# Two feed-forward layers over four batches: another order of work

### What is the reference?

```
wg = _dequant(w_gate, x.dtype)
wu = _dequant(w_up, x.dtype)
wd = _dequant(w_down, x.dtype)
gate = jnp.einsum('bsd,hd->bsh', x, wg)
up = jnp.einsum('bsd,hd->bsh', x, wu)
h = jax.nn.silu(gate) * up
return jnp.einsum('bsh,dh->bsd', h, wd)
```

### What was edited?

`ffn` is written anew, with the arithmetic, the tiles, the banks and the number of semaphores as they were. `batches` and `one_ahead` go, and every batch is straight code.

- Buffers: xT, h, the SiLU and the up copy have two each (indexed by batch for xT and h, by running j for the others). SiLU number i waits for product i - 1, no longer for product i.
- TensorE: for each batch gate and up of j = 0, then one half of the previous batch's down (four row tiles, one PSUM bank), gate and up of j = 1, the other half, the transposes of the next batch, gate and up of j = 2. The last batch's down stands behind all of it. Each half of down, of the transposes and of the copies to xT has its own semaphore step.
- ACT: the copies to xT of the next batch stand between j = 1 and j = 2.
- DVE: the norm of b + 2 is split. Statistics stand behind product (b, 1), the normed tiles behind product (b, 2), and the residual of b - 1 between the two, ahead of product (b, 2).
- The `alone` instructions of the norm are not in the new function.

The removed lines of `ffn` are those printed above; here they stand as "...":

```diff
@@ -219,76 +201,147 @@
 
     c, HC = core, 3
     with ExitStack() as ctx:
...
+        sb = lambda n, shape: core.sb(f"{name}_{n}", shape, F32, ctx)
+        stats, mv, rstd = sb("stats", [P, TPB, 6]), sb("mv", [P, TPB, 2]), sb("rstd", [P, TPB])
+        xn, xT = sb("xn", [P, TPB, D]), sb("xT", [P, 2, L])
+        h, sil, up = sb("h", [P, 2, HC, L]), sb("silu", [P, 2, L]), sb("up", [P, 2, L])
     prev = core.prev
...
+    S = lambda n: core.sem(f"{name}_{n}")
+    s_stats, s_mv, s_eps, s_rstd, s_xn = S("stats_done"), S("meanvar_ready"), S("eps_added"), S("rstd_ready"), S("normed")
+    s_tp, s_xT = S("transposed"), S("xT_ready")
+    s_gate, s_up, s_sil, s_upc = S("gate_ready"), S("up_ready"), S("silu_ready"), S("up_copied")
+    s_h, s_y, s_x = S("hidden_ready"), S("down_ready"), S("residual_ready")
+    XB, GB, UB, YB = 0, 2, 4, 6
+
+    def wide(bank):
+        return c.ps[:, bank:bank + 2, :].rearrange("p a n -> p (a n)")
+
+    def xb(b):
+        return c.x[:, b * TPB:(b + 1) * TPB, :].rearrange("p t d -> p (t d)")
 
     def tensor(e):
         e.wait_ge(*prev)
         e.wait_ge(s_w, n_w)
...
+
+        def transposes(b):
+            for k in range(2):
+                e.wait_ge(s_xn, b * TPB + 4 * (k + 1))
+                wait(e, s_xT, 2 * (b - 1) + k + 1)
+                for t in range(4):
+                    ins = e.transpose(c.ps[:, XB + k, t * P:(t + 1) * P], xn[:, 4 * k + t, :], c.ident[:, :])
+                ins.then_inc(s_tp, 1)
+
+        def gate_up(b, j):
+            if j == 0:
+                e.wait_ge(s_xT, 2 * (b + 1))
+            for w, bank, s_free, s_out in ((wg, GB, s_sil, s_gate), (wu, UB, s_upc, s_up)):
+                wait(e, s_free, HC * b + j)
                 for k in range(2):
...
+                    ins = e.matmul(c.ps[:, bank + k, :], w[:, j * P:(j + 1) * P], xT[:, b % 2, k * 512:(k + 1) * 512], start=True, stop=True)
+                ins.then_inc(s_out, 1)
+
+        def down(b, k):
             e.wait_ge(s_h, HC * (b + 1))
             wait(e, s_x, b)
...
+            for t in range(4):
                 for j in range(HC):
...
+                    T = slice((4 * k + t) * P, (4 * k + t + 1) * P)
+                    ins = e.matmul(c.ps[:, YB + k, t * P:(t + 1) * P], h[:, b % 2, j, T], wd[:, j, :], start=(j == 0), stop=(j == HC - 1))
+            ins.then_inc(s_y, 1)
+
+        transposes(0)
+        for b in range(B):
+            gate_up(b, 0)
+            if b:
+                down(b - 1, 0)
+            gate_up(b, 1)
+            if b:
+                down(b - 1, 1)
+            if b + 1 < B:
+                transposes(b + 1)
+            gate_up(b, 2)
+        down(B - 1, 0)
+        down(B - 1, 1)
 
     def scalar(e):
         e.wait_ge(*prev)
...
+
+        def turned(b):
+            wait(e, s_up, HC * (b - 1))
+            for k in range(2):
+                e.wait_ge(s_tp, 2 * b + k + 1)
+                e.activation(xT[:, b % 2, k * 512:(k + 1) * 512], c.ps[:, XB + k, :], ACT.Copy).then_inc(s_xT, 1)
+
+        def hidden_parts(b, j):
+            i = HC * b + j
+            e.wait_ge(s_gate, i + 1)
+            wait(e, s_h, i - 1)
+            e.activation(sil[:, i % 2, :], wide(GB), ACT.Silu, scale=scale).then_inc(s_sil, 1)
+            e.wait_ge(s_up, i + 1)
+            e.activation(up[:, i % 2, :], wide(UB), ACT.Copy, scale=scale).then_inc(s_upc, 1)
+
+        turned(0)
+        for b in range(B):
+            hidden_parts(b, 0)
+            hidden_parts(b, 1)
+            if b + 1 < B:
+                turned(b + 1)
+            hidden_parts(b, 2)
 
     def vector(e):
         e.wait_ge(*prev)
 
...
+        def norm(b):
+            for t in range(TPB):
+                e.bn_stats(stats[:, t, :], c.x[:, b * TPB + t, :]).then_inc(s_stats, 1)
+            e.wait_ge(s_stats, (b + 1) * TPB)
+            wait(e, s_rstd, b)
+            wait(e, s_xn, b * TPB)
+            for t in range(TPB):
+                e.bn_aggr(mv[:, t, :], stats[:, t, :]).then_inc(s_mv, 1)
+
+        def normed(b):
+            e.wait_ge(s_rstd, b + 1)
+            e.wait_ge(s_mv, (b + 1) * TPB)
+            wait(e, s_tp, 2 * b)
+            for t in range(TPB):
+                e.tensor_scalar(xn[:, t, :], c.x[:, b * TPB + t, :], mv[:, t, 0:1], rstd[:, t:t + 1], ALU.subtract, ALU.mult).then_inc(s_xn, 1)
+
+        def hidden(b, j):
+            i = HC * b + j
+            e.wait_ge(s_sil, i + 1)
+            e.wait_ge(s_upc, i + 1)
+            wait(e, s_y, 2 * (b - 1))
+            e.tensor_tensor(h[:, b % 2, j, :], sil[:, i % 2, :], up[:, i % 2, :], ALU.mult).then_inc(s_h, 1)
+
+        def residual(b):
+            e.wait_ge(s_y, 2 * (b + 1))
+            e.scalar_tensor_tensor(out=xb(b), in0=wide(YB), scalar=scale, in1=xb(b), op0=ALU.mult, op1=ALU.add).then_inc(s_x, 1)
+
+        norm(0)
+        normed(0)
+        norm(1)
+        normed(1)
+        for b in range(B):
+            hidden(b, 0)
+            hidden(b, 1)
+            if b + 2 < B:
+                norm(b + 2)
+            if b:
+                residual(b - 1)
+            hidden(b, 2)
+            if b + 2 < B:
+                normed(b + 2)
+        residual(B - 1)
 
     def gpsimd(e):
         e.wait_ge(*prev)
...
+        for b in range(B):
+            e.wait_ge(s_mv, (b + 1) * TPB)
+            wait(e, s_xn, b * TPB)
+            e.tensor_scalar(rstd[:, :], mv[:, :, 1], 1e-5, None, ALU.add).then_inc(s_eps, 1)
+            e.wait_ge(s_eps, b + 1)
+            e.tensor_tensor(rstd[:, :], rstd[:, :], c.neghalf[:, :], ALU.pow).then_inc(s_rstd, 1)
 
     core.add("tensor", tensor)
     core.add("scalar", scalar)
```

More of the change, by code:

```diff
@@ L42, in alone @@
     e.sem_inc(core.s_alone, 1)
[L45 to L60, removed]
 class Chain:
@@ L238, in tensor @@
         e.wait_ge(s_w, n_w)
[L239 to L243, removed]
-                for k in range(2):
[L245 to L250, removed]
+        def transposes(b):
[5 more added lines that the diff above has]
+                ins.then_inc(s_tp, 1)
@@ L252, in tensor @@
             wait(e, s_x, b)
-            for t in range(TPB):
+            for t in range(4):
                 for j in range(HC):
-                    m = e.matmul(c.ps[:, YB[t // 4], (t % 4) * P:(t % 4 + 1) * P], h[:, j, t * P:(t + 1) * P],
-                                 wd[:, j, :], start=(j == 0), stop=(j == HC - 1))
-            m.then_inc(s_y, 1)
+                    T = slice((4 * k + t) * P, (4 * k + t + 1) * P)
+                    ins = e.matmul(c.ps[:, YB + k, t * P:(t + 1) * P], h[:, b % 2, j, T], wd[:, j, :], start=(j == 0), stop=(j == HC - 1))
@@ L271, in vector @@
     def vector(e):
         e.wait_ge(*prev)
[L274 to L284, removed]
@@ L286, in vector @@
-        one_ahead(e, lambda b: norm.vector(e, b), hidden_and_residual)
+        def norm(b):
[12 more added lines that the diff above has]
+                e.tensor_scalar(xn[:, t, :], c.x[:, b * TPB + t, :], mv[:, t, 0:1], rstd[:, t:t + 1], ALU.subtract, ALU.mult).then_inc(s_xn, 1)
@@ L288, in gpsimd @@
+        norm(1)
[11 more added lines that the diff above has]
+        residual(B - 1)
     def gpsimd(e):
         e.wait_ge(*prev)
-        for b in batches(e):
-            norm.gpsimd(e, b)
+        for b in range(B):
[4 more added lines that the diff above has]
+            e.tensor_tensor(rstd[:, :], rstd[:, :], c.neghalf[:, :], ALU.pow).then_inc(s_rstd, 1)
```

### What did one profiled run look like?

The page is one execution under the profiler, slowest core; times in us unless marked ns, Lnnn a source line. Parts: engine busy times, 40 slices in busy tenths (PEclk is TensorE's granted clock), DMA queues, the critical chain, the costliest instruction groups (busy, mean ns, idle before and its releaser), DMA issues.

```text
span 4845.5 us, 92928 instructions
## 1 busy us (share of the span) xinstructions
PE 3972.9 (82%) x37240; PEld 1659.8 (34%) x37240; DVE 3183.2 (66%) x4646; ACT 2805.1 (58%) x5448; POOL 1147.4 (24%) x1376
## 2 busy tenths in 40 slices
PE   4888867877788768873998989888999999898982
PEld 2334344343344435551223232323222222233232
DVE  4777524444443367744987868677789999787832
ACT  2677622323212245430877778677889888777771
POOL 3221011010100103332222616162212122242413
PEclk7999988798886877865999999999999999999996
DMA  2222001001100000002113222222111111314112
GB/s 79 59 59 55 14 16 23 22 2 22 23 1 1 0 8 1 1 1 63 42 32 96 64 77 65 71 70 60 41 22 48 48 35 29 91 42 110 50 52 92
DMA packets 141118, 204.34 MB, mean 42 GB/s; under 512 B 51906, under 2 KB 88770, under 8 KB 140436
## 3 DMA queue, kind: packets, MB, share of 16 engines
q1 hardware_dynamic: 123924, 137.97, 11.5%
q0 software_dynamic: 16768, 60.49, 4.3%
HBM read 123.34 MB, written 64.68 MB: 39 GB/s over the span
## 4 chain that ended last, share of the span: by engine, by line
PE 54%; DVE 21%; ACT 7%; issue 6%; POOL 6%; DMA 4%; SPq 2%; POOLq 0%; DVEq 0%; ACTq 0%
PE ps L1117 11%; DVE stream_max_pieces L1317 8%; PE ps L1090 7%; PE ps L1102 5%; PE ps L545 3%; PE ps L1887 3%; PE ps L1203 2%; PE ps L504 2%; PE ps L1211 2%; PE ps L2578 1%; PE ps L255 1%; PE ps L1964 1%; PE ps L1963 1%; PE ps L1956 1%; ACT stream_probs L1229 1%
## 5 line engine op out<-in xcount | busy, mean ns | idle before, releaser
L1317 DVE TENSOR_REDUCE stream_max_pieces<-ps 128x2 f32<-128x1024 f32 x1536 | 1795.5, 1216 | 384.2 <-PE ps L1102 376.7
L1229 ACT ACTIVATE stream_probs<-ps 128x512 f32<-128x512 f32 x3072 | 1654.4, 600 | 335.5 <-PE ps L1090 313.3
L1117 PE MATMUL ps<-stream_probs,stream_v 128*16 128x256 f32 x12288 | 989.7, 395 | 31.7 <-issue 30.3
L1102 PE MATMUL ps<-stream_k_stack,stream_q_stack 48*128 48x512 bf16 x3072 | 661.9, 396 | 107.5 <-DVE stream_max_pieces L1317 75.2
L1090 PE MATMUL ps<-stream_q_stack,stream_k_stack 51*128 51x512 bf16 x3072 | 680.7, 396 | 24.5 <-ACT stream_probs L1229 8.2
L684 DVE TENSOR_REDUCE alibi_max_pieces<-ps 128x2 f32<-128x1024 f32 (+3 forms) x384 | 355.4, 952 | 140.2 <-PE ps L529 130.8
L625 ACT ACTIVATE alibi_probs<-ps 128x512 f32<-128x512 f32 (+3 forms) x768 | 333.8, 492 | 175.6 <-PE ps L510 142.0
L1117 PEld LDWEIGHTS ps<-stream_probs,stream_v 128*16 128x16 f32 x12288 | 203.8, 94 | 672.5 <-issue 390.0
L1090 PEld LDWEIGHTS ps<-stream_q_stack,stream_k_stack 51*128 51x128 bf16 x3072 | 181.9, 93 | 675.4 <-ACT stream_probs L1229 501.4
L309 POOL CAST stream_negmax_parts<-stream_negmax_t 128x32 bf16<-128x32 f32 x96 | 20.4, 212 | 1084.5 <-DVE stream_negmax_t L1306 1071.9
L1835 PE MATMUL ps<-delta_w_delta,ident 128*128 128x512 f32 x400 | 217.5, 676 | 63.0 <-DVE delta_branch_means L2209 28.3
(11 more groups left out here) (443 smaller groups left out, 5596.6 us busy)
## 6 DMA issues: line engine op xcount, KB each, us to landing
stream_q_terms_dram<-stream_q_parts SPq DMA_DIRECT2D x72, 256.0 KB
stream_k_terms_dram<-stream_k_parts SPq DMA_DIRECT2D x72, 256.0 KB
stream_q_stack<-stream_q_terms_dram SPq DMA_DIRECT2D x96, 192.0 KB
stream_k_stack<-stream_k_terms_dram SPq DMA_DIRECT2D x96, 192.0 KB
delta_v_shifted<-delta_v_padded SPq DMA_DIRECT2D x64, 158.0 KB, 3.5
alibi_q_terms_dram<-alibi_q_parts SPq DMA_DIRECT2D x24, 256.0 KB
alibi_k_terms_dram<-alibi_k_parts SPq DMA_DIRECT2D x24, 256.0 KB
alibi_q_stack<-alibi_q_terms_dram SPq DMA_DIRECT2D x32, 192.0 KB
```

The lines of the kernel that those rows point to most:

```text
L1102: ins = e.matmul(c.ps[:, mbank(key) + r, :], qs[R, buf, pair, qt * P:(qt + 1) * P], ks[R, buf, pair, kh * 512:kh * 512 + 512], start=True, ...
L1117: ins = e.matmul(c.ps[32 * j:32 * j + 16, 7, Q], v[:, b % 2, kt, GH * g + j, :], pr[:, (u + j // 2) % RP, j % 2, Q], start=(n == 0 and k = ...
L1229: e.activation(pr[:, u % RP, r, :], c.ps[:, ebank(key), :], ACT.Exp, scale=SCALE).then_inc(s_ed, 1)
L1317: e.tensor_reduce(mx[:, j % 2, kh, 4 * pair + qt % 4, :], c.ps[:, mbank(key):mbank(key) + 2, :], AXX, ALU.max).then_inc(s_md, 1)
```

### How long did it take before?

| | us |
|---|---|
| median of 3 runs | 4833.11 |
| lowest and highest run | 4823.82, 4839.2 |
| the profiled execution's own time | 4847.35 |
| its span, first to last instruction | 4845.5 |
| TensorE busy | 3972.9 (82%) |
| DVE busy | 3183.2 (66%) |
| ACT busy | 2805.1 (58%) |
| GpSimd busy | 1147.4 (24%) |
| mean granted TensorE clock | 0.878 of 2.4 GHz |

### What happened to the run time?

New time over old: 0.989, so faster.

The changed kernel takes 4780.65 us as the median of 9 runs, the kernel before 4833.11 us as the median of 9 runs beside them (4805.07 to 4851.2). The ratio is 0.989, with a 95% interval from 0.9868 to 0.9912. Faster by 52 us; forecast were 45 us, 4788.0, in a range of 4772 to 4806.

A forecast was written before the change was run, and what follows sets the result against it. TensorE was taken to bound the feed-forward layers, with 7.4 us of each 23.9 us pass lost to stops, tails and half clock. Gains of 23.2 and 21.9 us, together 45.1, from the median 4833.1 gave 4788.0 us, range 4772 to 4806.

The forecast's parts named there:

- The stream: TensorE's work between fill and tail: dense at full clock, 16.5 us a pass instead of 23.9, 66.0 us a layer.
- The rivals that would have left stops or the half clock in it: Half clock stays in interleaved down phases: 4797.4 us, 7%; first down half still waits in every batch: 4802.6 us, 5%.
- the one with a tail at every change between groups: Rival: every TensorE group change shows its 0.26 us tail, 10.4 us a layer, total 4808.8 us; chance 5%.
- The slower one (0.50 throughout): Rival: clock stays at 0.50 through the denser stream, adding 66 us a layer, total 4920 us; chance 3%.
- The cause of the half clock: TensorE's stops, not the down products, bring the half clock in down phases, costing 1.56 us a batch.
- The abstract rule of the Trainium skill that the prediction names: How long TensorE must stand still before the half clock returns; every stop of the loop pass is shorter than that.
- The cover: Ahead of the first down half: the 2.44 us chain stands beside the next batch's 3.44 us gate/up 0, margin 1.0.
- Fill: Layer start: transposes and xT copies go in halves, so the first gate starts earlier, saving 1.5 us a layer.
- Cold start: First gate and up groups run slow, as before: 2.9 us more in the first layer, 1.8 in the second.
- Tail: Last batch: uncovered stop 2.44 us, half clock in down 0.8 (half of 1.56), residual 1.3, per layer.
- Straight code: Writing the batch loops out costs 0; bounds nothing and 5 us a layer.
- The check by passes: Cross-check of a layer's gain: 23.9 − 16.5 = 7.4 us a pass, times three, plus 1.5, agrees with 23.

The follow-up runs named there:

- experiment 1: Kernel before, with two extra 512-column matmuls filling TensorE's stop ahead of each batch's down products; median 4823.69 us, ratio 0.9985.
- experiment 5: Changed kernel, with the first half of the previous batch's down between gate and up of j = 0 instead of behind up; 4784.35 us (one run).
- experiment 3: Changed kernel, with a single buffer each for the SiLU and the up copy; median 4779.5 us, ratio 0.992.
- experiment 4: Changed kernel, with each batch's down products right behind its own gate and up products, as before the change; median 4806.41 us, ratio 0.9953.
- experiment 8: Kernel before, with the hardware loops of the two feed-forward layers written out as straight code; median 4827.37 us, ratio 1.0.
- experiments 1, 5 and 6: The last of these: changed kernel plus seven warm-up matmuls at layer start and the last batch's up copy, product and residual in halves; medians 4766.25 and 4764.75 us.

### Why was the prediction right?

- **The stream.** 16.5 us a pass was forecast, 16.54 came; 66.0 us of work at full clock, no stop, clock at 1.00. The rivals that would have left stops or the half clock in it are refuted by the 58.00 of 58.00 us at 1.00, the one with a tail at every change between groups by the pass of 16.54, which has no room for its 2.6 us. The slower one (0.50 throughout) didn't come.
- **The cause of the half clock** was read from windows alone and is shown by experiment 1. The abstract rule of the Trainium skill that the prediction names ("TensorE: Matmul & The Clock Gate", section "HAM oscillation — how this bites in real kernels") allows every stop ahead of a down phase here. The traces don't agree: of 50 down phases behind a stop of 2.43 to 2.61 us, 33 were slow, and of 18 behind a stop of 0.71 to 0.73 us none was. What decides among the 50 is open.
- **The cover.** The margin of 1.0 us was right: experiment 5 shows the chain at 2.44 us.
- **Fill.** First gate 609.69 − 601.16 = 8.53 us after the first bn_stats; forecast were 8.7, before it was 10.2. The transposes and copies go in halves now, so the first copy no longer waits for all eight transposes.
- **Cold start.** Forecast 2.9 and 1.8 us. The first four groups take 618.50 − 609.69 = 8.81 us instead of 6.88, so 1.9; in the second layer 1590.73 − 1581.35 = 9.38, so 2.5. The sum is 4.4 against 4.7, and that it is so near is luck: layer by layer the forecast was 1.0 too high and 0.7 too low.

```profile
609.69 8.98 PE L240 MATMUL ps<-ffn_xT,wffn 128*128 128x512 f32 x16 [0.69 <-ACT ffn_xT L273]
618.50 1.04 PE L231 MATMUL ps<-ident,ffn_xn 128*128 128x128 f32 x8
...
1581.35 9.54 PE L240 MATMUL ps<-ffn_xT,wffn 128*128 128x512 f32 x16 [0.69 <-ACT ffn_xT L273]
1590.73 1.04 PE L231 MATMUL ps<-ident,ffn_xn 128*128 128x128 f32 x8
```

- **Tail.** The stop is 2.43 for 2.44. The clock was sized like the toss of a coin, 0.8 us a layer. It fell in all eight last down phases of four traces with this order (the changed kernel in three, experiment 3 in one), 1.56 us each, in one of two in experiment 4 and in neither of two in experiment 5. What decides is open. For this order the term was sized too low, by 1.5 us in all.
- **Straight code.** Forecast 0; experiment 8 shows nothing that can be told.
- **The check by passes** (7.4 us three times) was less good than it looked: the last of the three, 692.46 − 669.78 = 22.68 us in the trace before, has no stop ahead of its third gate. The sum doesn't rest on it.
- **The sum.** The layers take 81.5 and 82.0 us; forecast were 82.1 (677.8 − 595.72) and 81.0 (1685.8 − 1604.83). Over the traces they are 44.6 us shorter together (207.6, mean of two, less 163.0, mean of three); forecast were 45.1. The kernel as a whole: all 62 runs of before have a mean of 4829.8 us (standard error 1.5), all 21 of the changed kernel 4778.0 (2.8), 51.8 ± 3.2. 44.6 are the layers, 5 the last stage, and 2 are within the error. The prediction let all that follows the layers only move along with them. The last stage doesn't quite, and that part of the gain was not foreseen.

### What carries over to other kernels?

When an engine's stops sit between dependent groups, look at the granted clock behind each stop: here a stop of 2.4 us cost 1.6 more afterwards in two cases of three, and even filling it with useless matmuls paid for itself in the layer. Sum the chain that must be hidden, and put work of at least that length from a neighbouring batch behind its start; extra buffers may then be worth nothing. Judge changes of 10 us by the length of the stage in a trace, since another stage's clock can move a run by more than that.

### What did the runs show of the hardware that was not expected?

- The same layer with the same instructions (delta) takes from 849 to 884 us between traces, mostly by its time at the half clock: TensorE is busy 709.32 us at a mean of 0.81 in the longest, 669.95 us at 0.85 in one of the two shortest.
- Stops of 0.71 to 0.73 us ahead of down never brought the half clock (none of 18, in experiments 1, 5 and 6); one stop of 2.43 us by itself did so in eight of eight cases in the changed order and in none of two in experiment 5.
- Seven 256-column matmuls with no use for their result, 4.95 to 5.85 us long, were enough to have gate and up start at 1.00 in four layers of four.
